# Router logits as extra columns of the value and output projections, with the routing done in the residual's turn

**Trace summary.** One profiled execution on the slowest core, in us unless ns is written; L12 is line 12 of the kernel. 1 busy time (PEld: TensorE's weight loads), 2 busy tenths in 40 slices (PEclk: granted clock), 3 DMA queues, 4 the chain that ended last, 5 costly groups with the idle time before them and its releaser, 6 DMA issues.

```text
span 464.3 us, 10992 instructions
## 1 busy us (share of the span) xinstructions
PE 398.8 (86%) x2640; PEld 343.8 (74%) x2656; DVE 319.0 (69%) x1521; ACT 283.6 (61%) x761; POOL 248.3 (53%) x257
## 2 busy tenths in 40 slices
PE   3888999999999989677999999995599999999700
PEld 3677788888888878566888888884388888888500
DVE  4468888888888888844768555563188888888610
ACT  2767767777777767334555555552257888888620
POOL 4010455555555554545666666665005887888883
PEclk9999999999999999955999999998599999999955
DMA  8684111111111110321576554442533544452110
GB/s 278 196 301 127 48 48 46 46 46 46 46 46 46 46 52 20 84 53 36 143 197 177 137 140 133 123 128 93 156 82 104 137 128 134 129 140 76 44 43 10
DMA packets 40792, 47.15 MB, mean 102 GB/s; under 512 B 6499, under 2 KB 36070, under 8 KB 40496
## 3 DMA queue, kind: packets, MB, share of 16 engines
q1 hardware_dynamic: 33104, 28.80, 24.1%
q0 software_dynamic: 7648, 17.85, 10.7%
HBM read 26.18 MB, written 20.84 MB: 101 GB/s over the span
## 4 chain that ended last, share of the span: by engine, by line
PE 73%; DVE 13%; issue 5%; POOL 3%; ACT 2%; DMA 1%; SPq 1%; POOLq 0%; DVEq 0%; ACTq 0%
PE bank L1078 22%; PE bank L1226 13%; PE bank L1217 7%; PE bank L1052 6%; PE bank L1069 3%; PE bank L1185 3%; PE bank L1142 3%; PE bank L1132 3%; PE bank L1195 2%; PE bank L1121 2%; PE bank L1178 2%; DVE stats L690 2%; PE bank L1166 1%; POOL out L488 1%; PE bank L1150 1%
## 5 line engine op out<-in xcount | busy, mean ns | idle before, releaser
L604 ACT ACTIVATE silu_g<-bank 128x256 f32<-128x256 f32 x140 | 53.8, 384 | 68.7 <-PE bank L1078 68.4
L936 DVE TENSOR_TENSOR hidden<-silu_g,bank 128x256 f32<-128x256 f32 x140 | 58.8, 420 | 51.8 <-ACT silu_g L604 51.4
L439 POOL DMA_INDIRECT lower_rows<-rows_now x64 | 68.3, 1068 | 41.1 <-DVE rows_now L757 26.5
L1226 PE MATMUL bank<-w_s,hiddenT 128*128 x560 | 86.6, 277 | 0.2
L466 POOL DMA_INDIRECT upper_rows<-blk_in x70 | 67.3, 962 | 35.5 <-issue 29.9
L488 POOL DMA_INDIRECT out<-out_rows,to_token x70 | 69.3, 990 | 23.8 <-issue 15.8
L1226 PEld LDWEIGHTS bank<-w_s,hiddenT 128*128 128x128 f32 x560 | 73.9, 192 | 0.7 <-issue 0.5
L1078 PE MATMUL bank<-w_hi,blk_xT_hi 128*128 x140 | 68.7, 491 | 1.4 <-DVE blk_xT_lo L674 1.2
L448 POOL TENSOR_TENSOR rstd<-var_eps,minus_half 128x4 f32<-128x4 f32 x16 | 21.9, 1371 | 82.4 <-DVE var_eps L699 82.4
L1078 PE MATMUL bank<-w_lo,blk_xT_hi 128*128 x140 | 56.7, 405 | 0.0
L1078 PE MATMUL bank<-w_hi,blk_xT_lo 128*128 x140 | 56.6, 404 | 0.0
(11 more groups left out here) (173 smaller groups left out, 894.2 us busy)
## 6 DMA issues: line engine op xcount, KB each, us to landing
blk_in<-upper_rows SPq DMA_DIRECT2D x70, 130.0 KB, 2.3
blk_in<-lower_rows SPq DMA_DIRECT2D x70, 66.0 KB, 2.4
x_in<-in_x SPq DMA_DIRECT2D x16, 256.0 KB, 2.8
x_all<-in_x SPq DMA_DIRECT2D x16, 256.0 KB, 5.6
w_s<-in_w SPq DMA_DIRECT2D x1, 2048.0 KB, 9.4
upper_rows<-fill_upper SPq DMA_DIRECT2D x13, 130.0 KB, 3.7
upper_rows<-blk_in POOLq DMA_INDIRECT x70, 2.9
out<-out_rows,to_token POOLq DMA_INDIRECT x70, 2.3
```

The lines of the kernel that those rows point to most:

```text
L439: pool.indirect_dma_start(out=lower_rows[:, :], out_offset=bass.IndirectOffsetOnAxis(ap=rows_now[:, 1 - par, t, SLOT_NOW:SLOT_NOW + 1].bit ...
L604: nc.scalar.activation(silu_g[:, u % 2, :], B[u % 2][:, 0:INNER], ACT.Silu).then_inc(d_silu, 1)
L936: nc.vector.tensor_tensor(hidden[:, u % 2, :], silu_g[:, u % 2, :], B[u % 2][:, INNER:2 * INNER], ALU.mult).then_inc(d_mul, 1)
L1226: mm = nc.tensor.matmul(B[6 + u % 2][:, 0:DIM], hiddenT[:, u % 2, c * P:(c + 1) * P], w2_s[:, bass.ds(e, 1), c, :].rearrange("p a d -> p ( ...
```

**Timings so far.**

- median of 3 runs: 467.65 us (466.71 to 467.71)
- profiled execution, its own time: 466.24 us
- span in the trace: 464.3 us
- busy share: PE, PEld, DVE, ACT, POOL: 86%, 74%, 69%, 61%, 53%
- chain that ended last: PE 73%, DVE 13%, issue 5%, POOL 3%
- turns of stage A in the steady part: about 60 to 180 us of the span
- first and second visit of the experts: about 215 to 316 us, and 330 to 435 us

**Reference program.**

```python
q_prime, k_prime = _feature_map(q, R), _feature_map(k, R)   # exp(proj - 0.5 * sq_norm)
kv = jnp.einsum('bhnd,bhne->bhde', k_prime, v)
z = 1.0 / (jnp.sum(q_prime, axis=-1) + 1e-08)
out = jnp.einsum('bhnd,bhde,bhn->bhne', q_prime, kv, z)
attn = out.transpose(0, 2, 1, 3).reshape(b, n, DIM) @ Wo.T + bo
x = _layernorm(x + attn)

logits = jnp.einsum('bsh,eh->bse', x, router_w)
weights, indices = jax.lax.top_k(jax.nn.softmax(logits), 2)
weights = weights / (weights.sum(axis=-1, keepdims=True) + 1e-06)
gate, up = jnp.split(jnp.einsum('bsh,ehi->bsei', x, w13), 2, axis=-1)
y = jnp.einsum('bsei,eih->bseh', silu(gate) * up, w2)
x = _layernorm(x + sum over the 2 experts of weights * y)
```

**Change tried.** The router, centred over the features, is folded on chip into eight more columns of the value weights, of the output weights and of the value bias, so that the value and output projections deliver, beside their 128 columns, eight that add up to the centred logits before the division by the standard deviation. The eight columns of the value projection carry the input's own share and the bias'; they are kept for two turns. The transposes of the normalised rows, their copy and the logit matmuls go away. The order of the logits does not need the power, so the ranking works on the undivided logits, and only the gap that goes into the exponential is multiplied by rstd. The row numbers, weights and scatters of a group move from turn i-3 into the turn of its residual, i-2, and stage A has one turn fewer. The value projection now writes two banks, the output projection two halves in two banks, one of them shared with the row numbers. Two tiles of the expert stage are laid into the room of the weights that were read in; the rest of that is left out below.

```diff
+WIDE = DIM + EXPERTS
...
+        out_halves = [B[5][:, 0:2 * WIDE], B[7][:, 144:144 + 2 * WIDE]]
...
-            straight(EARLY_GROUPS + 2, GROUPS + 3)
+            straight(EARLY_GROUPS + 2, GROUPS + 2)
...
             def turn(i, par):
-                c, d = i - 2, i - 3
+                c = i - 2
 
                 def scatter(t):
                     pool.indirect_dma_start(
                         out=lower_rows[:, :],
                         out_offset=bass.IndirectOffsetOnAxis(
-                            ap=rows_now[:, 1 - par, t, SLOT_NOW:SLOT_NOW + 1].bitcast(U32), axis=0),
-                        in_=rows_now[:, 1 - par, t, 0:ROW],
-                        in_offset=None).then_inc(scattered[1 - par], 16)
+                            ap=rows_now[:, par, t, SLOT_NOW:SLOT_NOW + 1].bitcast(U32), axis=0),
+                        in_=rows_now[:, par, t, 0:ROW],
+                        in_offset=None).then_inc(scattered[par], 16)
 
                 if live(c):
                     pool.wait_ge(dv_eps, c + 1)
                     nc.gpsimd.tensor_tensor(rstd[:, :], var_eps[:, :], minus_half[:, :], ALU.pow).then_inc(pl_rstd, 1)
-                if live(d):
-                    ready = known(pool, d + 1)
+                    ready = known(pool, c + 1)
                     constants_stand(pool)
                     pool.wait_ge(dv_slot, ready)
                     pool.wait_ge(dv_pay, ready)
...
+                if live(c):
+                    act.wait_ge(dv_norm, c + 1)
+                    nc.scalar.activation(exp8[:, :, :], gap8_norm[:, :, :], ACT.Exp).then_inc(ac_exp8, 1)
                 if live(n):
                     act.wait_ge(pe_xT, n + 1)
                     nc.scalar.activation(xT_hi[:, 1 - par, :], B[0][:, :], ACT.Copy)
                     nc.scalar.activation(xT[:, 1 - par, :], B[0][:, :], ACT.Copy).then_inc(ac_xT, 1)
-                if live(c):
-                    act.wait_ge(pe_x2T, c + 1)
-                    nc.scalar.activation(x2T[:, :, :], B[6][:, :].rearrange("p (t d) -> p t d", t=GT),
-                                         ACT.Copy).then_inc(ac_x2T, 1)
...
+            nc.vector.tensor_scalar(center[:, :], ident[:, :], 1.0 / DIM, None, ALU.subtract).then_inc(c_fold, 1)
...
+            def halves(lo, hi):
+
+                return [half.rearrange("p (t d) -> p t d", t=2)[:, :, lo:hi] for half in out_halves]
+
             def turn(i, par):
-                n, a, b, c, d = i + 1, i, i - 1, i - 2, i - 3
+                n, a, b, c = i + 1, i, i - 1, i - 2
                 if live(c):
 
                     dve.wait_ge(pe_wo, c + 1)
...
-                    nc.vector.tensor_tensor(resid[:, :, :], B[5][:, :].rearrange("p (t d) -> p t d", t=GT),
-                                            x_all[:, bass.ds(c * GT, GT), :], ALU.add).then_inc(dv_res, 1)
+                    for m, part in enumerate(halves(0, DIM)):
+                        st = nc.vector.tensor_tensor(resid[:, 2 * m:2 * m + 2, :], part,
+                                                     x_all[:, bass.ds(c * GT + 2 * m, 2), :], ALU.add)
+                    st.then_inc(dv_res, 1)
+                    for m, part in enumerate(halves(DIM, WIDE)):
+                        st = nc.vector.tensor_tensor(logit[:, 2 * m:2 * m + 2, :], part,
+                                                     v_ext[:, par, 2 * m:2 * m + 2, DIM:WIDE], ALU.add)
+                    st.then_inc(dv_logit, 1)
...
-                if live(c):
-                    dve.wait_ge(pl_rstd, c + 1)
-                    nc.vector.scalar_tensor_tensor(shift[:, :], meanvar[:, :, 0], -1.0, rstd[:, :],
-                                                   ALU.mult, ALU.mult).then_inc(dv_shift, 1)
...
+                if live(c):
+                    constants_stand(dve)
+                    dve.wait_ge(dv_logit, c + 1)
+                    for t in range(GT):
+                        st = nc.vector.max(top8[:, t, :], logit[:, t, :])
+                    st.then_inc(dv_top, 1)
+                    constants_stand(dve)
+                    dve.wait_ge(dv_top, c + 1)
+                    for t in range(GT):
+                        st = nc.vector.max_index(idx8[:, t, :], top8[:, t, :], logit[:, t, :])
+                    st.then_inc(dv_idx, 1)
+                    nc.vector.tensor_tensor(gap8[:, :, :], top8[:, :, :], top8[:, :, 0:1].to_broadcast([P, GT, 8]),
+                                            ALU.subtract).then_inc(dv_gap, 1)
+                    dve.wait_ge(pl_rstd, c + 1)
+                    nc.vector.scalar_tensor_tensor(shift[:, :], meanvar[:, :, 0], -1.0, rstd[:, :],
+                                                   ALU.mult, ALU.mult).then_inc(dv_shift, 1)
+                    dve.wait_ge(dv_gap, c + 1)
+                    nc.vector.tensor_tensor(gap8_norm[:, :, :], gap8[:, :, :], bc(rstd[:, :], 2, [P, GT, 8]),
+                                            ALU.mult).then_inc(dv_norm, 1)
                 if isinstance(i, int) and i == EARLY_GROUPS + 2:
                     early_counts()
                 if live(a):
                     dve.wait_ge(pe_v, a + 1)
-                    nc.vector.tensor_tensor(v_tok[:, :, :], B[0][:, :].rearrange("p (t d) -> p t d", t=GT),
-                                            bc(bv_s[:, :], 1, [P, GT, DIM]), ALU.add).then_inc(dv_v, 1)
+                    for m, bank_m in enumerate((B[0], B[6])):
+                        st = nc.vector.tensor_tensor(v_ext[:, par, 2 * m:2 * m + 2, :],
+                                                     bank_m[:, 0:2 * WIDE].rearrange("p (t d) -> p t d", t=2),
+                                                     bc(bv_ext[:, :], 1, [P, 2, WIDE]), ALU.add)
+                    st.then_inc(dv_v, 1)
+                if live(c):
+                    dve.wait_ge(dv_idx, c + 1)
+                    nc.vector.tensor_tensor(ranked[:, :, 0], idx8[:, :, 0], idx8[:, :, 1], ALU.max)
+                    nc.vector.tensor_tensor(ranked[:, :, 1], idx8[:, :, 0], idx8[:, :, 1], ALU.min).then_inc(dv_rank, 1)
+                    nc.vector.tensor_tensor(swapped[:, :], idx8[:, :, 0], idx8[:, :, 1], ALU.is_gt)
+                    dve.wait_ge(dv_rank, c + 1)
+                    nc.vector.tensor_tensor(
+                        chosen[:, :, :].rearrange("p t (k e) -> p t k e", k=VISITS),
+                        bc(ranked[:, :, :], 3, [P, GT, VISITS, EXPERTS]),
+                        iota_e[:, :].unsqueeze(1).unsqueeze(1).to_broadcast([P, GT, VISITS, EXPERTS]),
+                        ALU.is_equal).then_inc(dv_cho, 1)
...
+                if live(c):
+                    dve.wait_ge(pe_place, c + 1)
+                    nc.vector.tensor_tensor(
+                        place[:, bass.ds(c + 1, 1), :, :].rearrange("p a t e -> p (a t) e"),
+                        B[7][:, 64:64 + (GT + 1) * VISITS * EXPERTS].rearrange("p (t e) -> p t e", t=GT + 1),
+                        place[:, bass.ds(c, 1), GT, :].to_broadcast([P, GT + 1, VISITS * EXPERTS]),
+                        ALU.add).then_inc(dv_place, 1)
...
-                    dve.wait_ge(pe_logit, c + 1)
-                    for t in range(GT):
-                        st = nc.vector.max(top8[:, t, :], B[7][:, t * EXPERTS:(t + 1) * EXPERTS])
-                    st.then_inc(dv_top, 1)
...
+                    dve.wait_ge(ac_exp8, c + 1)
+                    nc.vector.tensor_reduce(sum8[:, :], exp8[:, :, :], AX_X, ALU.add).then_inc(dv_sum, 1)
+                    nc.vector.scalar_tensor_tensor(share[:, :], exp8[:, :, 1], -1.0, swapped[:, :],
+                                                   ALU.add, ALU.mult).then_inc(dv_share, 1)
+                    dve.wait_ge(dv_place, c + 1)
                     nc.vector.tensor_tensor(
+                        picked[:, :, :], chosen[:, :, :],
+                        place[:, bass.ds(c + 1, 1), 0:GT, :].rearrange("p a t e -> p (a t) e"),
+                        ALU.mult).then_inc(dv_pick, 1)
+                    dve.wait_ge(dv_sum, c + 1)
+                    nc.vector.tensor_scalar(wden[:, :], sum8[:, :], 1e-6, 1.0, ALU.mult, ALU.add).then_inc(dv_wd, 1)
+                    pay = rows_now[:, par, :, :]
+                    dve.wait_ge(dv_pick, c + 1)
+                    with nc.allow_low_precision(reason="row numbers are whole and below 2**24"):
+                        nc.vector.tensor_reduce(
+                            pay[:, :, SLOT:SLOT + 2 * PAYLOAD].rearrange("p t (k c) -> p t k c", k=VISITS)[:, :, :, 0]
+                            .bitcast(U32),
+                            picked[:, :, :].rearrange("p t (k e) -> p t k e", k=VISITS), AX_X, ALU.add).then_inc(dv_slot, 1)
+                    dve.wait_ge(dv_share, c + 1)
+                    dve.wait_ge(dv_wd, c + 1)
+                    nc.vector.tensor_tensor(wden2[:, :], wden[:, :], exp8[:, :, 1], ALU.add).then_inc(dv_wd2, 1)
```

(159 more changed lines are left out.)

**After the run.** Run time went up by 3.4%.

The changed kernel takes 483.46 us (median of 4 runs, 481.71 to 483.73) against 467.19 us before: a ratio of 1.034, 95% interval 1.0311 to 1.0369. It is slower by 16.3 us; the forecast was 498 us with a range from 485 to 514.

A forecast was written before the change was run, and what follows sets the result against it. TensorE bound the kernel before; after the change a closed loop through GpSimd would set the turn. 30 us for the turns, plus 2 for the fold, less about 3 for the drain; forecast 498 us, 485 to 514.

The forecast's parts named there:

- closes a loop through GpSimd's queue: In each turn, the next power waits behind the scatters, VectorE waits for it at `shift`, and the payload comes last; slower 0.92.
- 2.3 us more in each of about 13 turns: Steady turns: a lap of 13.2 us against 10.9 before, 30 us more in all.
- the fold of the router into the weights: Work on chip ahead of the first turn, estimated to add 2 us.
- the drain into the experts' blocks: The way from the last turns into the expert blocks becomes shorter, giving back about 3 us.
- A lap of the loop: Power, shift to payload, then payload to the end of the last scatter: 13.2 us a turn.
- From the payload to the end of the last scatter: GpSimd's part of the lap after the payload, read from the timeline before as 6.13 us.
- from `shift` to the payload: VectorE's part of the lap: stretches of 3.53 and 1.66 us, plus an estimated 0.4 for what is new.
- The 1.44: The rstd power on GpSimd, counted in the lap as 1.44 us.
- TensorE's need: TensorE's work a turn falls from 10.9 to about 9.8 us, without logit matmuls and transposes but with wider projections.
- the 10.5 that the prediction gave for this case: If scatters did not hold up the next power, turns would fall to VectorE's 10.5 us.
- 459 us for an open loop: Strongest way to the other side: scatters not holding up the power, with the drain, about 459 us; faster 0.06.
- a loss of granted clock: TensorE, idling in each turn, may lose granted clock; this is the upper end of the range, 514 us.

**Why the time rose as forecast, and by half as much.**

**The direction and the mechanism were right.** The prediction said that writing the payload (the row numbers and weights that a group's scatters read) last in the turn closes a loop through GpSimd's queue: the next group's power, the variance to -1/2, stands behind the scatters, VectorE waits for the power, and the payload waits for VectorE. This is the main cause of the 16.3 us, and the runs show it. With the scatters issued behind the next group's power, which opens the loop, and the rest of the change kept, the kernel took 460.73 us instead of 483.46, and a turn 11.13 us instead of 12.71. A useless second power of 1.04 us behind the scatters lengthened each turn of the changed kernel by 1.01 us (499.07 us in all, one run) and left the kernel before where it was (ratio 0.9979, 0.9957 to 1.0). And writing the payload last in the kernel before, without any of the new columns, took it to 525.57 us (one run). So the closed loop costs 23 us, and all else of the change saves about 6 us.

In the trace of the changed kernel a power whose input was ready at 121.43 us began at 124.24, behind the scatters of another group. The Trainium skill, page "TensorE: Matmul & The Clock Gate", section "Architectural detail: the array is 16× 32×32, not 1× 128×128", says that GpSimd's queue is strictly first in, first out on each of its cores. The trace agrees.

**The term that failed is the 30 us for "2.3 us more in each of about 13 turns".** It was the largest of the sum: 30 us for the turns, 2 for the fold of the router into the weights, less 3 for the drain into the experts' blocks, on top of 468 us (that makes 497; the forecast was put at 498). Between the first and the last group's residual the kernel became 21.6 us longer, not 30.

- A lap of the loop was forecast as 13.2 us and is 12.71. From the payload to the end of the last scatter 6.12 us were measured (6.13 forecast), from `shift` to the payload 5.51 (5.6 forecast), but the power takes 1.04 us and not 1.44. The 1.44 had been read in a turn in which VectorE began a large subtraction 0.15 us before the power. In the closed loop the power starts 2.8 us later than its input is ready; that subtraction is over by then, and VectorE stands still and waits. With the loop opened the power follows the subtraction closely again and took 1.49 us. A duration read in one overlap was put into a place where that overlap is gone. That the 6.13 held is in part luck: one of the four scatters is slow in either kernel, but it was the first before (1.51 us) and is the third now (1.43).
- The lap before was taken as 10.9 us from a count of matmuls; the starts of the powers give 11.05. Each lap thus lost 1.65 us and not 2.3, and ten steady laps 16.3 us.
- "About 13 turns" alike hid a mixture. The first two intervals gained 1.1 us in sum; at the first group the loop has no scatters to wait for. The three in which the tables of the experts' blocks are made, or that drain, lost 6.4 us. With the loop opened these three took 0.8 us less than before the change: in the closed loop the table work lies on the lap, between `shift` and the payload (8.4 us from one to the other at the first of them, instead of 5.51).

**The drain was worth more than forecast.** From the last residual to the first hidden transposes the time fell from 13.19 to 7.97 us, 5.2 us against "about 3". There the way from the rows through transposes, copy and logit matmuls is gone, for which VectorE waited 5.30 us in the kernel before:

```profile
211.03 0.39 DVE L798 MAX8 top<-bank 128x8 f32<-128x8 f32 x4 [5.30 <-PE bank L1185]
```

The stretch ahead of the first residual, where the fold lies, grew by 1.2 us and not 2. These two together make 3 us of the miss.

**What the new columns bring lies almost all in that drain.** The prediction took TensorE's need from 10.9 to 9.8 us a turn (its own terms give 9.6 to 9.7). With the loop opened TensorE was busy for 97.1 of 110 us, where it had been 106.4, or 9.8 us a turn:

```profile
60.00:170.00 110.00, 97.14 (x661) 80.69 (x660) 96.43 (x544) 75.23 (x149) 53.25 (x50) 1.00 0.16 49
```

And yet the turn is 11.13 us, not the 10.5 that the prediction gave for this case; the saving shows as idle time. By the trace a ring without GpSimd holds it, which no run here tested: residual, statistics, ranking and attention on VectorE without a pause (8.2 us from the residual's start to the end of `attn`), then transposes on TensorE, a copy on ScalarE and the output projection, 2.9 us until the next residual. Before, the logit matmuls had filled TensorE's wait for that copy. Of the 6.2 us by which the span of this variant is shorter than before, 5.2 are the drain and 2.4 the laps, less 1.2 ahead of the first residual and 0.2 elsewhere. That the prediction's 459 us for an open loop lies near the measured 460.73 is luck: its sum used turns that were too short, a drain that was too small, and left out the 2 us that it gave the fold.

**The clock did not fall.** The prediction put a loss of granted clock at the upper end of its range. In the changed kernel's steady turns TensorE idles for at most 1.6 us at a time, and the granted clock is 1.00 (2.4 GHz) from 60 to 170 us.

**What to carry to other kernels.**

Before an operation is moved to another place in a turn, follow the ring through every in-order queue that it feeds: add what lies between the move's two ends and compare the sum with the turn, for an engine that is busy for half the time (GpSimd, 50% here) can set the pace when its work is released late. Issue what others wait for (here a power of 1 us) ahead of what nobody waits for in this turn (four scatters). And take durations for such a sum from a stretch in which the neighbours do what they will do after the change.

**What the runs showed of the hardware.**

How long GpSimd's power on 128x4 elements took depended on what VectorE had begun before it. It took 1.34 to 1.51 us where VectorE's subtraction of two 128x512 operands in on-chip memory (`q_sq_lo`) had begun 0.08 to 0.25 us earlier, in the kernel before and in the changed kernel with the loop opened. It took 1.04 us where VectorE stood still, in the closed loop. But it also took 1.04 us in the last two groups of the kernel before, where VectorE worked on small operations all the while, and in two groups with the loop opened, where the same subtraction began 0.03 and 0.06 us after the power and took its usual time (0.71 and 0.69 us). The scatters behave alike: one that began just behind a subtraction of that size took 1.42 to 1.52 us, the others 0.95 to 1.04. The lines are the subtraction ahead of the kernel before's power of 1.44 us, a power and a subtraction that follows it with the loop opened, and a subtraction and a scatter of the changed kernel:

```profile
124.64 0.69 DVE L707 TENSOR_TENSOR q_sq_lo<-q_sq,q_sq_hi 128x512 fp32r<-128x512 f32 x1
...
168.15 1.04 POOL L457 TENSOR_TENSOR rstd<-var_eps,minus_half 128x4 f32<-128x4 f32 x1 [4.47 <-DVE var_eps L716]
168.18 0.71 DVE L724 TENSOR_TENSOR q_sq_lo<-q_sq,q_sq_hi 128x512 fp32r<-128x512 f32 x1
...
121.44 0.69 DVE L722 TENSOR_TENSOR q_sq_lo<-q_sq,q_sq_hi 128x512 fp32r<-128x512 f32 x1
121.53 1.43 POOL L448 DMA_INDIRECT lower_rows<-rows_now  x1 [0.30 <-issue]
```

The Trainium skill, page "SBUF — State Buffer", section "Who interferes with whom", says that a VectorE instruction with two inputs in that memory contends with a GpSimd instruction that reads it. The long durations agree, though no run here isolated the operand, and the power that began first shows no contention.

With the payload written last in the kernel before, a TensorE that had been idle for 3.39 us came back at a lower granted clock: it was 1.00 (2.4 GHz) up to 106 us, 0.91 on average from 106 to 108, within the idle time, and 0.50 (1.2 GHz) from 108 to 114. Eight matmuls then took 2.26 us. After a wait of 2.42 us in the same kernel the clock was 1.00 and they took 1.22; waits of 1.6 us in the changed kernel left it at 1.00. In the lap at the lower clock VectorE waited longer for TensorE (2.30 us instead of 0.98 ahead of the ranking), and the way from `shift` to the payload took 9.71 us instead of 7.13. That made every other steady lap of this run 2 us longer.
